# Four adapter series gathered behind the long products at the end of each group

**Profiler page.** How to read it: one execution, slowest core, us unless ns; L and a number is a source line. 1 busy time by engine, 2 the same in 40 slices (tenths; PEclk the granted TensorE clock), 3 DMA queues, 4 the chain that set the end, 5 groups by cost and what they waited for, 6 DMA issues and landing times.

```text
span 1059.8 us, 21414 instructions
## 1 busy us (share of the span) xinstructions
PE 1050.7 (99%) x7992; PEld 1020.7 (96%) x7992; DVE 853.8 (81%) x1287; ACT 717.4 (68%) x1260; POOL 28.3 (3%) x79
## 2 busy tenths in 40 slices
PE   9999999999999999999999999999999999999998
PEld 7999999999999999999999999999999999999997
DVE  7899887878798887878678787877488888888887
ACT  5756546755748566566557567465598888889885
POOL 0000000000000000000000000000000000000000
PEclk9999999999999999999999999999999999999999
DMA  8577769698977989878886889778798978888873
GB/s 301 193 249 278 238 224 293 192 313 254 291 229 250 255 258 298 249 261 239 259 262 216 282 255 288 237 265 254 269 364 297 337 299 330 314 314 337 285 276 139
DMA packets 164747, 284.63 MB, mean 269 GB/s; under 512 B 10979, under 2 KB 125860, under 8 KB 149284
## 3 DMA queue, kind: packets, MB, share of 16 engines
q1 hardware_dynamic: 164644, 283.26, 80.4%
HBM read 193.96 MB, written 89.26 MB: 267 GB/s over the span
## 4 chain that ended last, share of the span: by engine, by line
PE 90%; DVE 4%; DMA 2%; ACT 1%; issue 1%; SPq 1%; DVEq 0%; ACTq 0%
PE acc L1856 34%; PE acc L2018 25%; PE acc L1862 17%; PE acc L1784 5%; PE acc L1828 5%; PE acc L2053 3%; PE acc L1794 2%; DMA wq_raw<-state_scratch 1%; DMA state_scratch<-e_sb 1%; DMA x_raw<-x_t 1%; DVE x_sb L1303 0%; DVE xt_lo L1146 0%; SPq L521 0%; PE acc L1963 0%; ACT xt_hi L724 0%
## 5 line engine op out<-in xcount | busy, mean ns | idle before, releaser
L1856 PE MATMUL acc<-xt_hi,w_pair 128*128 128x256 f32 x1680 | 213.9, 279 | 1.9 <-issue 1.9
L1856 PE MATMUL acc<-xt_hi,v_hi 128*128 128x256 f32 x896 | 212.6, 278 | 0.2 <-ACT acc L724 0.2
L1856 PE MATMUL acc<-xt_hi,v_lo 128*128 128x256 f32 x896 | 212.4, 277 | 0.0
L1856 PEld LDWEIGHTS acc<-xt_hi,w_pair 128*128 128x128 f32 x1680 | 203.7, 189 | 2.1 <-issue 2.1
L1856 PEld LDWEIGHTS acc<-xt_hi,v_hi 128*128 128x128 f32 x896 | 168.4, 188 | 0.4 <-ACT acc L724 0.4
L1856 PEld LDWEIGHTS acc<-xt_hi,v_lo 128*128 128x128 f32 x896 | 168.5, 188 | 0.0
L1706 DVE COPY_PREDICATED out_sb<-mask,acc 128x1024 f32<-128x1024 uint8 (+1 forms) x65 | 85.8, 1321 | 46.6 <-PE acc L2018 46.5
L2018 PE MATMUL acc<-u_hi,f_hi 128*128 128x512 f32 (+1 forms) x320 | 123.2, 385 | 0.1
L724 ACT ACTIVATE acc<-acc 128x512 f32<-128x512 f32 x93 | 54.0, 582 | 100.0 <-PE acc L1862 94.8
L2018 PE MATMUL acc<-u_lo,f_hi 128*128 128x512 f32 (+1 forms) x320 | 117.6, 367 | 0.0
L2018 PE MATMUL acc<-u_hi,f_lo 128*128 128x512 f32 (+1 forms) x320 | 117.5, 367 | 0.0
(11 more groups left out here) (201 smaller groups left out, 2152.7 us busy)
## 6 DMA issues: line engine op xcount, KB each, us to landing
w_pair<-weight_scratch SPq DMA_DIRECT2D x71, 1024.0 KB, 5.7
x_scratch<-x_sb SPq DMA_DIRECT2D x32, 1024.0 KB, 8.5
out<-out_sb SPq DMA_DIRECT2D x63, 512.0 KB, 4.8
x_raw<-x_t SPq DMA_DIRECT2D x30, 1024.0 KB, 9.1
u_raw<-x_scratch SPq DMA_DIRECT2D x14, 2048.0 KB, 11.9
wq_raw<-state_scratch SPq DMA_DIRECT2D x16, 1024.0 KB, 8.3
a_raw<-lora_a SPq DMA_DIRECT2D x128, 64.0 KB, 3.1
b_raw<-lora_b SPq DMA_DIRECT2D x128, 64.0 KB, 2.1
```

What stands on the lines that cost most here:

```text
L1856: pe.matmul(by_row(bank_part(bank, i)), w[:, k, i, :], hi[:, k, :, :], start=opens and i == 0 and k == 0 and s == 0, stop=False, skip_grou ...
```

**Old kernel.**

- median of three runs: 1060.03 us
- the profiled execution, its time: 1061.48 us
- the profiled execution, its span: 1059.8 us
- PE busy: 1050.7 us, 99% of the span
- DVE busy: 853.8 us, 81%
- ACT busy: 717.4 us, 68%
- all waits of PE in the trace: 5.5 us, the longest 1.9 us
- granted TensorE clock: 0.998 of full speed
- chain that ended last: PE 90%, DVE 4%, DMA 2%

**Task.**

```
...
result = einsum('bsd,od->bso', x, base_weight) + base_bias
A, Bw = lora_A_w[adapter_ids], lora_B_w[adapter_ids]
h = einsum('bsd,brd->bsr', x, A)
x = x + result + einsum('bsr,bor->bso', h, Bw)
...
K = 2 * einsum('hn,hnl->hl', Ct, exp(P)).real        # one filter per head
y = irfft(rfft(u, 2L) * rfft(K, 2L))[..., :L] + u * D
x = x + y * (arange(L) < length)
```

**Patch.** In each of the groups 1 to 15 the program order of TensorE is changed at the group's end. Before: p5, p4, end_22, end_21 of parity 0, then the same of parity 1. After: p5 and p4 of parity 0, p5 and p4 of parity 1, then end_22 and end_21 of parity 0, then those of parity 1. No instruction is added or removed, every wait and every signal stays with its instruction, and the orders of ACT, DVE, GpSimd and SyncE are unchanged. Group 0 is unchanged.

```diff
                 for p in range(2):
                     p5(p, g)
                     p4(p, g)
+                for p in range(2):
                     end_22(p, g)
                     end_21(p, g)
```

**Effect.** The kernel now needs 1.3% more time.

The changed kernel took 1073.59 us, the median of four runs (1072.35 to 1075.13), against 1060.32 us for the kernel before in the same comparison: 13.3 us more, a ratio of 1.0132 with a 95% interval from 1.0119 to 1.0145. The prediction was 1064.7 us with a range up to 1067.8, so the direction was right and the size was missed by 8.9 us.

The account below looks back on a forecast made before the run. The prediction took TensorE to bound the kernel; 3.0 us at the last group's convolution start, 0.6 before states_odd and 1 in the other groups made 4.6 us, giving 1064.7 us, range 1062.6 to 1067.8.

Parts of the forecast that it names:

- nothing could be saved: Whole kernel: TensorE is busy 99% and its waits sum to 5.5 us; removing no matmul, the change can only open waits.
- The last group: At the last group's end: the convolution starts 3.0 us later, and some 0.6 us more is lost before states_odd.
- the term for the other groups: Groups before the last: the delay is mostly hidden; a group or two may wait at end_11, 0 to 3 us, likeliest 1.
- some 2.3 us: At the groups' ends on ACT: how much later take_p5(1) runs, behind the later out_21(0).
- ACT and DVE had idle time there: Groups before the last: this idle time, with 5.6 us of TensorE work in the next p1 products, hides take_p5(1)'s delay.
- the loads behind the store of x1: Adapter loads delayed by the later store; a group or two with much filter work may wait a little at end_11.
- The sum of 4.6 us: Whole kernel: total predicted loss, 3.0 us at the convolution's start, 0.6 before states_odd and 1 in the other groups.

**Why the direction was right and the size wrong.**

The main cause of the 13.3 us is that `take_p5(1)`, ACT's copy of parity 1's p5 result, comes later in groups 1 to 14, by 2.1 to 3.5 us counted from the end of the group's last series (2.9 us on average): it stands in ACT's queue behind `out_21(0)`, which waits for the series `end_21(0)`, now run behind parity 1's long products. DVE's sum `out_12(1)` needs that copy, and all that DVE does next is late with it. Delaying that copy alone in groups 1 to 14, by 3.1 us on average and with TensorE's order as before, took 1069.89 us, 10.0 us slower, with TensorE's waits in the same places. With only the series `end_21(0)` behind parity 1's products the kernel took 1073.27 us, the whole loss. With only `end_22(0)` there it took 1067.91 us, 8.6 us slower: the copy was on time, but DVE waited in `out_22(0)` ahead of `out_12(1)`. So either late series is enough to make DVE late.

- That nothing could be saved, since no matmul is removed and TensorE was already 99% busy, was right. Of the 13.0 us by which the profiled span grew, 10.9 us are waits of TensorE.
- The last group was worked out as 0.6 us ahead of p5(1), 3.0 us from there to the convolution's start with that 0.6 included, and 0.6 us before `states_odd`, 3.6 us in all. The mechanism was right and the sum near. With the new order in the last group alone the kernel took 1063.62 us against 1059.32, 4.3 us slower, where the waits are 0.2 and 2.2 us and a stretch of 3.4 us at a granted clock of 0.50 follows. The clock was no term of the sum, and it is in these 4.3 us: four of the five executions had a mean granted clock of 0.998 and took 1063.61 to 1063.79 us, the fifth had 1.000 and took 1062.50. In the changed kernel the first wait was 1.9 us, as a filter load reached ACT later; a load's landing time had been taken as fixed.
- **The step that failed is the term for the other groups**, "0 to 3 us in all, likeliest 1". It measured some 9 us (13.3 less the 4.3 of the last group). Its delay of `take_p5(1)`, "some 2.3 us", was at the low end of the 2.1 to 3.5 us measured. What was wrong is that "ACT and DVE had idle time there". DVE's idle time before `out_12(1)`, 3.36 us in one group of the kernel before, was itself the wait for `take_p5(1)`. Behind it DVE works without a pause through the filter steps to t2, its combination of x for the next group's second product: in group 1, `out_12(1)` moved by 3.56 us and t2 by 3.58 us. On ACT the copy `seed_b(1)` stands behind the split of T2, which needs t2, and TensorE's p2(1) needs `seed_b(1)`. The slack at that point was 2.2 us, and the rest became a wait of 1.2 us. It is the first of four such new waits (2.9 us together).
- The prediction held only the loads behind the store of x1 to be at risk, with "a little" of waiting at `end_11`. Waits of 2.2 and 0.7 us did come at `end_11`, but DVE's low part of h ended them, at the end of the same chain of DVE's work and not behind an adapter load. The path of the store is real all the same: delaying the store of parity 0 alone, by 2.1 to 5.7 us (3.4 on average, as in the changed kernel), took 1065.22 us, 5.3 us slower. With ACT and DVE reordered to take parity 1's parts first, the kernel stayed 8.7 us slower; its longest wait ahead of the last group, 2.8 us, was for a load of weights that landed 5.5 us later than in the kernel before.
- How the 9 us divide between the engines' queues and the DMA queue is settled for one execution only. In the profiled one of the changed kernel seven waits of 6.3 us ahead of the last group's p5(1) are ended by ACT or DVE (0.4 us of this was there before), and one of 0.6 us by a load. At the last group's p5(1) it waited 1.9 us for a copy behind the late filter load, where the new order in the last group alone has 0.2 us and the late store alone 1.3 us. For the medians it stays open, as the shares do not add up (10.0 + 5.3 + 4.3 is more than 13.3): the delays overlap, since the late copy alone also holds back parity 1's store (from 109.83 to 113.21 us at the start of group 2) and the loads behind it.
- The sum of 4.6 us on 1060.03 gives 1064.6 us, a tenth under the 1064.7 that was forecast; it changes nothing.

The Trainium skill, page PSUM — Partial Sum Buffer, section Engine vs sequencer instructions, calls the queues of ScalarE and VectorE "strict FIFO". The traces agree: in group 1 ACT did nothing for 4.75 us ahead of `out_21(0)`, until 103.17 us, and `take_p5(1)` ran at 103.90 behind it, though its input was there: in the kernel with ACT reordered the same copy ran at 99.25 us.

**What to carry to other kernels.**

When a producer's order changes, walk the in-order queues of its consumers: whatever stands behind a wait that grew is late too, even if its own input is early. Idle time in front of an instruction is not slack if it ends with the very thing that the change delays; slack is measured further down, at the first idle time that something else ends, or at the bottleneck's own next need. Where the next loads wait behind a store, its start counts as a computation's does.

**What the runs showed of the hardware.**

The granted clock need not react alike to the same gap. After a wait of 2.17 us of TensorE the kernel with the last group alone changed had a stretch of 3.4 us at 0.50, the lower of the two levels, 1.2 GHz; the fully changed kernel, with the same wait of 2.17 us at the same place, kept the full clock. The windows of the kernel after (us; then busy time of PE, PEld, DVE, ACT, POOL; granted clock; DMA share, GB/s):

```profile
771.70:774.10 2.40, 0.25 (x3) 0.06 (x2) 0.28 (x2) 2.40 (x7) 0.00 (x0) 1.00 0.56 171
774.10:779.00 4.90, 4.30 (x20) 3.39 (x21) 2.29 (x8) 2.74 (x10) 0.00 (x0) 1.00 1.03 224
```

The kernel before has such a stretch as well, right behind its longest wait, 1.9 us at 516.8 us, where the changed kernel waited 1.7 us and kept the full clock. The row of the kernel before:

```profile
516.80:520.20 3.40, 3.37 (x16) 3.40 (x17) 0.47 (x2) 1.00 (x2) 0.00 (x0) 0.51 0.82 340
```

By an estimate from the two levels, a stretch of 3.4 us at half the clock costs at most 1.7 us, which is the order of the differences between runs of these kernels; so a comparison of two single traces carries this much on either side. And with a store that starts 3.4 us later on average the time of a kernel varied by 8 us from run to run, though no computation was changed.
